# At a stage boundary: constant rows by DMA, a split ahead of a residual, a store not awaited, a norm one group later

### What is the reference?

```python
def ffn(h):                                    # routed feed-forward
    Q, K, V = h @ q_w + q_b, h @ k_w + k_b, h @ v_w + v_b      # 16 heads, 8 wide
    ao = softmax(Q @ K.T / sqrt(8)) @ V
    m = concat(ao, 0) @ o_w + o_b
    combine = top2(softmax(m @ router_w + router_b))           # of 8 experts
    return h + 0.3 * sum_e(combine_e * (gelu(m @ w1_e + b1_e) @ w2_e + b2_e))

def attn(h):                                   # linear attention, segments of 64 tokens
    for each segment:                          # 8 heads, 64 wide
        att_mem = (elu(q) + 1) @ mem / ((elu(q) + 1) @ z)
        mem, z = mem + (elu(k) + 1).T @ v, z + sum(elu(k) + 1)
        att = gate * att_mem + (1 - gate) * softmax(q @ k.T / 8) @ v
    return att @ Wo

x = x + 0.5 * ffn(layernorm(x))
x = x + attn(layernorm(x))
x = x + 0.5 * ffn(layernorm(x))
```

### What does the change do?

- The 48 zero rows of both stacks are copied by four DMAs from tile shared[2], which GpSimd clears a batch earlier than before; the rows of ones come by one DMA. GpSimd's fills of the stacks are dropped.
- GpSimd splits k first and adds the residual afterwards; the residual's store xr is issued behind the 24 stack copies.
- SP no longer waits for the last store of x2 in the linear attention; it waits for it in f2, ahead of loading w2 over that memory. Tile x3 is placed first, so that only w2 lies over it.
- In f2 the norm of its second batch (statistics, deviation, root, refine, normalise) comes one group later.

```diff
--- before.py
+++ after.py
@@ -393,6 +393,8 @@
             def fetch_w2():
                 if fold is not None:
                     sp.wait_ge(small_filled, 1)
+                if begun:
+                    sp.wait_ge(given["x_stored"], 16)
                 load_w2(sp)
 
             def fill_second_stack():
@@ -537,7 +539,7 @@
 
                             wait(act, pv_used, e * SC + i - 7)
                             act.activation(PT[:, i % 8, :], score_bank(e, i)[:, :], ACT.Exp).then_inc(probs_ready, 1)
-                    if f is not None and g == (1 if f < START + 2 else 0):
+                    if f is not None and g == ((2 if begun else 1) if f < START + 2 else 0):
                         root(f)
                     if f is not None and g in FRONT:
                         FRONT[g](f)
@@ -741,6 +743,7 @@
                 dve.tensor_scalar(AO[par][:, :, LAT + 1], w["token"][:, :], float((a - START) * S), None, ALU.add)
                 dve.tensor_copy(rows_i[:, :, :], rows_f[:, :, :]).then_inc(rows_ready, 1)
 
+            LATER = 1 if begun else 0
             EARLY = {0: statistics, 1: deviation}
             FRONT = {2: refine, 3: normalise}
             AHEAD = {14: statistics, 15: deviation}
@@ -760,10 +763,11 @@
                             maximum(s, i)
                         if s is not None and i < 2:
                             evacuate_v(s, parity(s, 1, par), i)
-                        if f is not None and f < START + 2 and g in EARLY:
-                            EARLY[g](f, s_front, i % HQ)
-                        if f is not None and g in FRONT:
-                            FRONT[g](f, s_front, i % HQ)
+                        late = LATER if f == START + 1 else 0
+                        if f is not None and f < START + 2 and g - late in EARLY:
+                            EARLY[g - late](f, s_front, i % HQ)
+                        if f is not None and g - late in FRONT:
+                            FRONT[g - late](f, s_front, i % HQ)
                         if ahead is not None and g in AHEAD:
                             AHEAD[g](ahead, fronts[ahead], i % HQ)
                         if p is not None and g in POST:
@@ -1282,7 +1286,7 @@
 
 
         R = shared[2][:, :].rearrange("p (t n d) -> p t n d", n=2, d=D)
-        X = [sb(f"x{i}", [P, T, D]) for i in range(XB)]
+        X = {i: sb(f"x{i}", [P, T, D]) for i in [XB - 1, *range(XB - 1)]}
         HS = sb("hs", [P, T, D])
         stats, mv = sb("stats", [P, T, 6]), sb("mv", [P, T, 2])
         ve, lg, sd, rs = sb("ve", [P, T]), sb("lg", [P, T]), sb("sd", [P, T]), sb("rs", [P, T])
@@ -1347,7 +1351,8 @@
         n_q_ready, n_k_ready, n_v_ready = ffn_sem("q_ready"), ffn_sem("k_ready"), ffn_sem("v_ready")
         n_q3_ready, n_k3_ready, n_split_stored = ffn_sem("q3_ready"), ffn_sem("k3_ready"), ffn_sem("split_stored")
         n_half_loaded = [ffn_sem(f"half_loaded{i}") for i in range(2)]
-        n_constant_rows, n_zeroed, last_stored = ffn_sem("constant_rows0"), sem("next_zeroed"), sem("last_y_stored")
+        n_constant_rows, n_zeroed, last_stored = ffn_sem("constant_rows0"), sem("next_zeroed"), new_sem("last_y_stored")
+        n_fixed_rows = sem("next_fixed_rows")
         n_dve_front, n_dve_first, n_pool_front = ffn_sem("dve_front"), ffn_sem("dve_first"), ffn_sem("pool_front")
 
         SA, LB, OB, RING = bank[0:2], bank[2:4], bank[4], bank[5:8]
@@ -1371,6 +1376,17 @@
             for a in range(1, XB):
                 load_x(a)
             for b in range(B - 1):
+                if b == B - 2:
+
+                    sp.wait_ge(n_zeroed, 1)
+                    sp.wait_ge(am_filled, TILES - T)
+                    for to in range(2):
+                        for n in range(2):
+                            sp.dma_start(shared[to][K_TERMS:K_MAX, n * 4 * S:(n + 1) * 4 * S],
+                                         shared[2][K_TERMS:K_MAX, :]).then_inc(n_fixed_rows, 16)
+                    sp.dma_start(KS[K_MAX:K_MAX + PARTS, :, :].rearrange("p h (x y) -> p (h x) y", y=P),
+                                 ffn["ones_b"][K_MAX:K_MAX + PARTS, :].unsqueeze(1).to_broadcast([PARTS, FH * S // P, P])) \
+                      .then_inc(n_constant_rows, 48)
                 sp.wait_ge(y_ready, (b + 1) * T)
                 sp.dma_start(x_out[b].rearrange("(t p) d -> p t d", p=P), X[b % XB][:, :, :]).then_inc(y_stored, 16)
                 sp.wait_ge(y_stored, (b + 1) * 16)
@@ -1379,13 +1395,12 @@
                 if b == XB:
                     sp.dma_start(NX[:, :, :], x_out[0].rearrange("(t p) d -> p t d", p=P)).then_inc(n_x_loaded, 16)
 
-            sp.wait_ge(n_xr_ready, NEXT + 1)
-            sp.dma_start(xr[0].rearrange("(t p) d -> p t d", p=P), NXR[:, :, :]).then_inc(n_xr_stored, 16)
             sp.wait_ge(n_q3_ready, NEXT + 1)
             sp.dma_start(q_scr.rearrange("c r t -> r c t"), q3).then_inc(n_split_stored, 16)
             sp.wait_ge(n_k3_ready, NEXT + 1)
             sp.dma_start(k_scr.rearrange("c r t -> r c t"), k3).then_inc(n_split_stored, 16)
             sp.wait_ge(n_constant_rows, 3 * 16 * 2)
+            sp.wait_ge(n_fixed_rows, 16 * 4)
             sp.wait_ge(n_split_stored, NEXT * 32 + 32)
             for half_of in range(2):
                 heads = slice(half_of * FH // 2, (half_of + 1) * FH // 2)
@@ -1393,8 +1408,9 @@
                     for to, source in ((QS, q_scr[i]), (KS, k_scr[j])):
                         sp.dma_start(to[n * kph:(n + 1) * kph, heads, :],
                                      source.rearrange("(h k) t -> k h t", k=kph)[:, heads, :]).then_inc(n_half_loaded[half_of], 16)
+            sp.wait_ge(n_xr_ready, NEXT + 1)
+            sp.dma_start(xr[0].rearrange("(t p) d -> p t d", p=P), NXR[:, :, :]).then_inc(n_xr_stored, 16)
             sp.wait_ge(n_xr_stored, NEXT * 16 + 16)
-            sp.wait_ge(last_stored, 16)
 
         @block.gpsimd
         def _(pool):
@@ -1431,32 +1447,19 @@
             pool.wait_ge(init, INIT)
             pool.wait_ge(gate_step, 2)
             for b, t in SLOTS:
+                if (b, t) == (B - 2, 0):
+                    pool.wait_ge(rows_read, B)
+                    pool.memset(shared[2][:, :], 0.0).then_inc(n_zeroed, 1)
                 for place in "ABCD":
                     gate_values(b, t, place)
                 if t == 1:
                     next_rows(b + 3)
 
-            pool.wait_ge(rows_read, B)
-            pool.memset(shared[2][:, :], 0.0).then_inc(n_zeroed, 1)
-            pool.wait_ge(n_zeroed, 1)
+            pool.wait_ge(n_fixed_rows, 16 * 4)
             for two in range(2):
                 at = two * 16 + kph
                 pool.memset(NV.rearrange("p t (g two) c -> p t g two c", two=2)[:, :, :, two, at:at + 1],
                             1.0).then_inc(n_zeroed, 1)
-            pool.wait_ge(n_zeroed, 3)
-            pool.wait_ge(am_filled, TILES - T)
-            for i in range(2):
-                pool.memset(shared[i][0:K_MAX, :], 0.0).then_inc(n_constant_rows, 16)
-            pool.memset(KS[K_MAX:K_MAX + PARTS, :, :], 1.0).then_inc(n_constant_rows, 16)
-
-            pool.wait_ge(n_constant_rows, 3 * 16 * 2)
-            pool.wait_ge(n_hs_ready, NEXT + 1)
-            pool.wait_ge(y_stored, (XB + 2) * 16)
-            pool.tensor_tensor(NXR[:, :, :], NHS[:, :, :], half[:, :].unsqueeze(2).to_broadcast([P, T, D]),
-                               ALU.mult).then_inc(n_xr_half, 1)
-            pool.wait_ge(n_xr_half, NEXT + 1)
-            pool.tensor_tensor(NXR[:, :, :], NXR[:, :, :], NX[:, :, :], ALU.add).then_inc(n_xr_ready, 1)
-
             s = StepsFrom(pool, n_pool_front, NEXT * 6 - 3, 3)
             nothing = zero[:, :].to_broadcast([P, S])
             pool.wait_ge(filled["mem"], B * U)
@@ -1466,6 +1469,13 @@
             s.own(pool.tensor_tensor(k3[:, 1, :], kres, nothing, ALU.add))
             pool.tensor_tensor(k3[:, 2, :], kres, k3[:, 1, :], ALU.subtract).then_inc(n_k3_ready, 1)
             s.end()
+
+            pool.wait_ge(n_hs_ready, NEXT + 1)
+            pool.wait_ge(y_stored, (XB + 2) * 16)
+            pool.tensor_tensor(NXR[:, :, :], NHS[:, :, :], half[:, :].unsqueeze(2).to_broadcast([P, T, D]),
+                               ALU.mult).then_inc(n_xr_half, 1)
+            pool.wait_ge(n_xr_half, NEXT + 1)
+            pool.tensor_tensor(NXR[:, :, :], NXR[:, :, :], NX[:, :, :], ALU.add).then_inc(n_xr_ready, 1)
 
         @block.scalar
         def _(act):
@@ -2102,7 +2112,7 @@
                     attend(None, {
                         "QS": shared[0][0:99, :].bitcast(BF16).rearrange("p (h s) -> p h s", s=S),
                         "KS": shared[1][0:99, :].bitcast(BF16).rearrange("p (h s) -> p h s", s=S),
-                        "V": shared[2][:, :].rearrange("p (t h c) -> p t h c", t=S // P, h=H)})
+                        "x_stored": sem("last_y_stored"), "V": shared[2][:, :].rearrange("p (t h c) -> p t h c", t=S // P, h=H)})
```

### What does the profiler show before the change?

One profiled execution on the slowest core, in us unless ns is written; L12 is line 12 of the kernel. 1 busy time (PEld: TensorE's weight loads), 2 busy tenths in 40 slices (PEclk: granted clock), 3 DMA queues, 4 the chain that ended last, 5 costly groups with the idle time before them and its releaser, 6 DMA issues. The chain is left out here.

```text
span 2107.0 us, 39017 instructions
## 1 busy us (share of the span) xinstructions
PE 1845.9 (88%) x12520; PEld 1017.5 (48%) x12520; DVE 1520.1 (72%) x3831; ACT 923.7 (44%) x1694; POOL 710.2 (34%) x871
## 2 busy tenths in 40 slices
PE   4999999999949995899999987899999999589990
PEld 2543333333238884466666655233333332178880
DVE  1678988888446664788888775878888988346665
ACT  1046666666812221444444432166666667512220
POOL 3221333231236664222222143222432331346660
PEclk9679999999969998899999998699999999889995
DMA  8436343332012224111111004436333330123227
GB/s 194 79 51 135 64 76 66 64 62 34 19 62 73 70 73 140 45 41 39 39 39 39 21 2 99 77 62 144 68 65 70 58 65 15 32 94 117 83 69 249
DMA packets 144657, 152.51 MB, mean 72 GB/s; under 512 B 18601, under 2 KB 132777, under 8 KB 144105
## 3 DMA queue, kind: packets, MB, share of 16 engines
q1 hardware_dynamic: 122742, 107.86, 23.2%
q0 software_dynamic: 12928, 34.49, 5.0%
q10 hardware_dynamic: 8787, 7.66, 1.3%
HBM read 86.75 MB, written 58.34 MB: 69 GB/s over the span
## 5 line engine op out<-in xcount | busy, mean ns | idle before, releaser
L635 DVE TENSOR_REDUCE f_M<-bank 128x1 f32<-128x512 f32 x1024 | 672.8, 685 | 167.7 <-PE bank L912 157.6
L539 ACT ACTIVATE f_PT<-bank 128x512 f32<-128x512 f32 x1024 | 565.9, 607 | 265.3 <-PE bank L931 260.5
L912 PE MATMUL bank<-f_KS,f_QS 96*128 96x512 bf16 x768 | 302.5, 399 | 24.1 <-DVE f_M L635 15.7
L931 PE MATMUL bank<-f_QS,f_KS 99*128 99x512 bf16 x768 | 283.5, 386 | 18.9 <-ACT f_PT L539 12.7
L931 PEld LDWEIGHTS bank<-f_QS,f_KS 99*128 99x128 bf16 x768 | 74.7, 100 | 284.9 <-ACT f_PT L539 200.0
L941 PE MATMUL bank<-f_PT,f_V 128*32 128x512 f32 x1536 | 205.2, 604 | 0.0
L1425 POOL TENSOR_TENSOR la_V<-la_VP,gate 128x512 f32<-128x512 f32 x32 | 41.2, 1289 | 309.2 <-ACT la_VP L1490 309.2
L1178 PE MATMUL bank<-f_room,f2m_gT 128*128 x568 | 138.3, 387 | 0.2
L468 POOL DMA_INDIRECT routed_rows<-f_AO,f_rows_i x128 | 123.5, 965 | 42.4 <-issue 42.4
L1178 PE MATMUL bank<-f_room,f1m_gT 128*128 x568 | 136.0, 383 | 0.3
L912 PE MATMUL bank<-shared 96*128 96x512 bf16 x256 | 108.1, 428 | 22.6 <-DVE f_M L635 13.3
(11 more groups left out here) (301 smaller groups left out, 3334.7 us busy)
## 6 DMA issues: line engine op xcount, KB each, us to landing
f_QS<-q_parts SPq DMA_DIRECT2D x144, 64.0 KB
f_KS<-k_parts SPq DMA_DIRECT2D x132, 64.0 KB
f_room<-in_L_ffn_w SPq DMA_DIRECT2D x2, 4096.0 KB, 20.5
fc_rows<-expert_rows SPq DMA_DIRECT2D x16, 512.0 KB, 9.9
xr<-f_xr SPq DMA_DIRECT2D x15, 512.0 KB, 3.2
shared<-expert_rows POOLq DMA_DIRECT2D x14, 512.0 KB, 5.2
q_parts<-f_q SPq DMA_DIRECT2D x15, 384.0 KB, 2.5
k_parts<-f_k SPq DMA_DIRECT2D x15, 384.0 KB, 2.5
```

The source lines that it names most:

```text
L539: act.activation(PT[:, i % 8, :], score_bank(e, i)[:, :], ACT.Exp).then_inc(probs_ready, 1)
L635: dve.tensor_reduce(M[:, t, h:h + 1], SCM[(a * SC + i) % 3][:, :], AX.X, ALU.max).then_inc(scm_drained, 1)
L912: pe.matmul(SCM[(a * SC + i) % 3][:, :], QS[par][0:K_MAX, h, t * P:(t + 1) * P], KS[par][0:K_MAX, h, :], start=True, stop=True).then_inc(s ...
L931: pe.matmul(score_bank(a, i)[:, :], KS[par][0:K_EXP, h, t * P:(t + 1) * P], QS[par][0:K_EXP, h, :], start=True, stop=True).then_inc(sce_fi ...
```

### How fast was the old version?

| | us |
|---|---|
| median of three runs | 2107.76 |
| lowest, highest | 2103.41, 2107.80 |
| profiled execution, its own time | 2108.78 |
| its span in the profile | 2107.0 |
| busy: TensorE (PE) | 1845.9 (88%) |
| busy: VectorE (DVE) | 1520.1 (72%) |
| busy: ScalarE (ACT) | 923.7 (44%) |
| busy: GpSimd (POOL) | 710.2 (34%) |
| linear attention's last work, f2's first work | 1302.79, 1309.18 |

### Did it help?

New time over old: 0.9961, so close to no change.

| | before | after |
|---|---|---|
| median of ten runs, us | 2107.85 | 2098.7 |
| lowest, highest | 2102.07, 2109.53 | 2097.34, 2100.39 |
| span of the profiled execution | 2107.0 | 2098.7 |
| ratio after to before | | 0.9961, 95% interval 0.9952 to 0.9969 |

By the medians the change makes the kernel faster by 9.15 us; by the ratio it is 0.39%, some 8.2 us. The page after differs little in its averages: VectorE is busy 7.3 us less and GpSimd 14.1 us less, and TensorE 2.7 us less.

What follows compares the result with a forecast made beforehand. At the boundary after the linear attention, VectorE and TensorE were taken to bound the kernel until the last output tile, then the synchronizing queue's barrier. About 10 us there plus 2 us in the next stage gave 2095.5 us, range 2087 to 2102.

Steps and rivals of the forecast that it cites:

- First step: Linear attention's normalisation and q split: fills by DMA and moved earlier remove a stall, about 8 us; q split gains 1 us.
- the stall: VectorE's normalisation of four tiles takes 10.41 us during GpSimd's fills, TensorE idling 7.78 us; expected to go, about 8 us.
- the q split loses its neighbour: In the linear attention, GpSimd's residual no longer runs beside the q split; worth an estimated 1 us.
- Second step: Boundary to the second routed stage: x store wait goes, residual's store wait stays; next stage starts about 10 us earlier, not 17.
- its 17.1 us: The synchronizing queue's wait for the last x store at the linear attention's end; expected to go, not credited in full.
- Third step: Start of the next stage: VectorE's 2.40 us wait for the second batch's x is filled with maxima, about 2 us more.
- The strongest way to the other side: Late constant copies or residual store keep k split and barrier waiting, later norm starves TensorE: 2112 us; slower given 0.05.

### Why was the prediction right in its size, and where its steps missed?

**The main cause.** The change gains 9.15 us because GpSimd's fills of the stacks no longer hold VectorE. With the fills alone changed (the constant rows by DMA, the small fill of their source a batch earlier) the kernel took 0.9961 of its former time, the ratio of the whole change; with the fills put back and everything else kept it took 0.9998. Before, VectorE's four normalising operations took 10.41 us beside GpSimd's fills; after, 2.13 us.

**First step: the stall goes, about 8 us, and the q split loses its neighbour, about 1 us.** The stall held in size and place: the four operations are 8.28 us shorter. In the trace before, the last two of them, from 1253.60 to 1260.87, ran beside the fill of 96 partitions and ended 0.15 us after it; the first had run beside an addition and then the small fill.

```profile
1250.27 1.19 POOL L1428 TENSOR_TENSOR la_VP<-la_VP,la_V 128x512 f32<-128x512 f32 x1
1251.41 1.79 POOL L1440 MEMSET shared<- 128x2048 f32 x1
...
1253.60 7.27 DVE L100 TENSOR_SCALAR la_hs<-la_x,la_mv,la_rs 128x256 f32<-128x256 f32 x2
...
1269.78 2.36 POOL L1458 TENSOR_TENSOR la_x<-la_x 128x1024 f32<-128x1024 f32 x1
1270.34 2.09 DVE L1621 CAST la_sk<-la_low 128x512 bf16<-128x512 f32 x1 [2.14 <-ACT la_low L1522]
```

The last output tile comes 9.99 us earlier, counted from the normalisation, against the 9 us of the two terms. That the total came so near is luck, since the step mis-sized one term and left out two effects, and the three nearly cancel. For the q split's term the prediction showed no row. Its four operations took 2.34 us instead of 6.27 (each of its two casts 0.43 instead of 2.09 and 1.27), of which VectorE gave back 1.84 in a wait for scores, so it was worth about 2 us instead of 1. The first effect left out is TensorE's granted clock, which before was 0.74 on average from 1260.8 to 1271.2, behind TensorE's 7.78 us of idle time, and 0.59 from 1280 to 1284, each a mix of its two levels of 1.2 and 2.4 GHz. After, it was 1.00, the upper level, in the same work, and the stretch from the normalisation's end to the q split's start took 7.99 us instead of 9.48. Two windows before, then one after:

```profile
1260.80:1271.20 10.40, 9.95 (x74) 7.10 (x75) 7.04 (x18) 2.89 (x5) 10.24 (x3) 0.74 0.15 52
1280.00:1284.00 4.00, 4.00 (x30) 3.19 (x33) 3.19 (x9) 0.63 (x2) 0.00 (x0) 0.59 0.41 64
...
1254.60:1263.70 9.10, 9.01 (x92) 6.13 (x92) 7.11 (x19) 2.88 (x6) 0.26 (x2) 1.00 0.20 62
```

Against it, the residual, moved behind the k split, now runs beside a pair of VectorE products of two tiles in SBUF, which took 4.59 us instead of 1.39 and held TensorE for 3.10 us. With the residual left ahead of the k split, in the kernel with the fills alone, the last output tile came another 3.16 us earlier, and the casts of the q split took 0.43 us there too, as the residual had ended at 1257.35, well ahead of them (1260.92). So the residual's move was not needed for the q split, and it cost time.

The Trainium skill, in "SBUF — State Buffer" under "Who interferes with whom", says of the pair of ports that VectorE and GpSimd share that a VectorE operation in a mode that uses both pairs, which a tensor_scalar or a cast can enter, contends with GpSimd: "Whoever issues first gets the shared pair for the whole instruction". A VectorE operation with two inputs in SBUF, it says, contends only with a GpSimd operation that reads SBUF. The traces agree on both, though none shows the mode: normalising operations with one tile as input, three of which took 0.40 us each after, were stretched to as much as 3.68 us by a fill, which only writes; the pair of two-input products kept its 1.38 us beside a fill of three partitions and was stretched to 4.59 us by the residual, which reads.

**Second step: the dropped wait is not worth its 17.1 us, since the residual's store now lands behind the copies; the next block starts about 10 us earlier.** The size held: counted from the normalisation, the next block starts 58.73 - 48.77 = 9.96 us earlier, and the gap between the last x store's issue and the next block stayed at 6.8 us. The 17.1 us were misread as something that a removed wait could give back: the store was issued only at 1302.40, and landed 6.3 us later, so the other 10.8 us went by before it, in waiting for the last output tile. The mechanism was right only in part. It spoke of a store queued behind the copies, as if its place in the queue delayed it. With the residual's store issued from another engine's queue it still took 16.5 us to land, against 17.4. What holds the boundary is the 24 stack copies themselves, whichever store is awaited: in six kernels the next block began 27.5 to 29.8 us after the first copy was issued. With half of these copies moved behind the boundary the gap fell from 6.81 to 0.83 us and the kernel took 2093.04 us, a ratio of 0.9937. Awaiting the x store again moved the gap by 0.55 us only, to 7.36 us. So taking away the named wait gained next to nothing. The earlier end came from the earlier k projection, with which the copies started earlier (19.56 us behind the normalisation's start, against 29.92 before); the work ahead of it had been behind the stall.

**Third step: VectorE's wait of 2.40 us is filled, about 2 us more.** The wait went, but the term was too large, and the traces do not show that the later norm gained anything. The second batch's norm ended 17.0 us into the block with the later norm and without it, since the statistics started 3.9 us into the block either way: before, when x had landed, 3.9 us after its issue, and after, behind more maxima. What VectorE did earlier came back as new waits: TensorE waited 1.55 us for the norm, since its transposes come in the same group of the program as before, and VectorE then 2.00 us for a score:

```profile
1318.43 0.69 PE L829 MATMUL bank<-ident,f_hs 128*128 128x128 f32 x2 [1.55 <-DVE f_hs L100]
...
1324.83 0.69 DVE L637 TENSOR_REDUCE f_M<-bank 128x1 f32<-128x512 f32 x1 [2.00 <-PE bank L916]
```

From the block's start to the norm of its third batch the traces show 65.92 to 67.42 us in four kernels with the later norm, and 67.54 and 65.76 us in two without: the spread is larger than the effect. (With half of the copies moved behind the boundary, where VectorE waited for x again, it was 67.66.)

**The sum.** Forecast were 12 us and 2095.5 us (2107.76 less 12 is 2095.76); measured were 9.15 us and 2098.7 us, within the range of 2087 to 2102. Of the difference of 2.85 us, the third term, which the runs do not show, accounts for up to 2; the rest is not attributed. From the normalisation to the norm of the next block's third batch the traces show 11.06 us, but the spans differ by 8.3 only: the profiled execution after came 2.16 us later to this stretch, and lost 0.6 behind it. The strongest way to the other side, late constant copies that hold the k split, did not come: the five constant copies were issued from 1246.43 us on, and GpSimd's next fill, which waits for the zero rows, started at 1254.64, nearly 10 us ahead of the k split at 1264.43.

### What carries over to other kernels?

Look at what the neighbour on GpSimd does when a VectorE operation takes several times its usual duration: here a fill of constants, itself off the critical chain, held that chain for 8 us. Before crediting a removed wait, name what ends next; at a block's end that may be the same drain of transfers, under another store's name, and then only an earlier start or fewer transfers help. And when an operation is moved off one collision, look up what it will run beside in its new place.

### What was not expected of the hardware?

A 512 KB store issued right behind 24 copies of 64 KB landed 16.5 to 17.4 us after its issue from either of two queues, and 2.9 us after it when nothing was in flight. The Trainium skill, in "DMA: Bandwidth & Descriptors" under "Queues, rings and completion order", says that the increment that reports a transfer done lands only after every earlier write of the same DMA engine, across its queues. The times from the two queues, 17.4 and 16.5 us, agree with that. No run here shows when the store's bytes themselves were written.

The fill of 96 partitions x 4096 elements stretched VectorE's operations; beside the fill of three partitions that follows it, VectorE's reductions (0.68 us) and pairs of products (1.38 us) kept their usual times. No normalising operation or cast ran beside that second fill, so whether one would have been held too stays open.
